# Graph network on one core: where scales, a weight split and a bias are computed around the batches of three tiles

**Trace summary.** How to read it: one execution, slowest core, us unless ns; L and a number is a source line. 1 busy time by engine, 2 the same in 40 slices (tenths; PEclk the granted TensorE clock), 3 DMA queues, 4 the chain that set the end, 5 groups by cost and what they waited for, 6 DMA issues and landing times.

```text
span 2124.1 us, 34652 instructions
## 1 busy us (share of the span) xinstructions
PE 2078.3 (98%) x12749; PEld 1292.0 (61%) x12749; DVE 1416.2 (67%) x3210; ACT 921.3 (43%) x1289; POOL 913.4 (43%) x1106
## 2 busy tenths in 40 slices
PE   7999999999999999999999999999999999999997
PEld 4666666656666666666566666666666556656664
DVE  8989754344777788777877676565566647865552
ACT  4444454443545554443445554333344433334331
POOL 3222158724333321265544555443346622437662
PEclk9999999999999999999999999999999999999999
DMA  5998999995999989998787766566789837766552
GB/s 184 234 223 199 220 211 175 170 191 165 224 227 228 244 228 228 224 228 205 261 304 246 216 192 188 181 245 220 268 322 328 245 104 232 233 224 216 194 194 102
DMA packets 342287, 463.14 MB, mean 218 GB/s; under 512 B 238067, under 2 KB 238265, under 8 KB 341990
## 3 DMA queue, kind: packets, MB, share of 16 engines
q1 hardware_dynamic: 301750, 288.23, 53.2%
q0 software_dynamic: 40368, 172.69, 26.8%
HBM read 235.03 MB, written 179.98 MB: 195 GB/s over the span
## 4 chain that ended last, share of the span: by engine, by line
PE 88%; DVE 5%; DMA 3%; issue 2%; POOL 1%; ACT 1%; SPq 0%; POOLq 0%; DVEq 0%; ACTq 0%
PE ps_h L1168 68%; PE ps_h L1192 11%; PE ps_z L1128 4%; PE ps_e L1271 1%; PE ps_e L1272 1%; PE ps_e L1261 1%; PE ps_e L1262 1%; DMA row_in_wide<-rows,pos_agg 1%; DVE bn L1358 1%; DMA row_x<-in_x,perm_x 1%; DMA res<-x_rows 0%; DVE z_lo L1424 0%; DMA edge_mem<-rows,sorted_dst_i 0%; DVE pre L1380 0%; DVE pre L1384 0%
## 5 line engine op out<-in xcount | busy, mean ns | idle before, releaser
L1168 PE MATMUL ps_h<-w_hi,x_keep 128*128 128x384 f16 x2808 | 582.0, 326 | 2.2 <-issue 2.2
L1168 PEld LDWEIGHTS ps_h<-w_hi,x_keep 128*128 128x128 f16 x2808 | 273.5, 98 | 178.3 <-issue 3.4
L1168 PE MATMUL ps_h<-w_hi,z_hi 128*128 128x384 f16 x1452 | 356.0, 327 | 0.4 <-DVE w_lo L1348 0.4
L1168 PE MATMUL ps_h<-w_lo,z_hi 128*128 128x384 f16 x1452 | 355.8, 327 | 0.0
L1168 PE MATMUL ps_h<-w_hi,z_lo 128*128 128x384 f16 x1452 | 355.4, 327 | 0.0
L1168 PE MATMUL ps_h<-w_lo,x_keep 128*128 128x384 f16 x1404 | 342.9, 326 | 0.0
L984 ACT ACTIVATE row_wide<-ps_h,grow 128x768 f32<-128x768 f32 x159 | 142.9, 899 | 363.3 <-PE ps_h L1168 361.9
L1424 DVE TENSOR_TENSOR z_lo<-ps_z,z_hi 128x768 f16<-128x768 f32 x121 | 115.4, 953 | 200.5 <-ACT z_hi L997 199.9
L799 POOL TENSOR_SCALAR veps<-mv 128x1 f32<-128x1 f32 x158 | 48.0, 304 | 449.0 <-DVE mv L1361 446.2
L1168 PEld LDWEIGHTS ps_h<-w_lo,z_hi 128*128 128x128 f16 x1452 | 142.5, 98 | 94.8 <-issue 1.4
L1168 PEld LDWEIGHTS ps_h<-w_hi,z_lo 128*128 128x128 f16 x1452 | 142.4, 98 | 94.6 <-issue 1.0
(11 more groups left out here) (268 smaller groups left out, 3638.6 us busy)
## 6 DMA issues: line engine op xcount, KB each, us to landing
rows<-row_wide SPq DMA_DIRECT2D x159, 384.0 KB
rows<-row_wide SPq DMA_DIRECT2D x40, 385.5 KB
row_in_wide<-in_x SPq DMA_DIRECT2D x40, 384.0 KB, 4.2
row_in_wide<-rows SPq DMA_DIRECT2D x40, 384.0 KB, 4.9
x_rows<-pre SPq DMA_DIRECT2D x40, 384.0 KB, 4.5
res<-x_rows SPq DMA_DIRECT2D x40, 384.0 KB, 4.8
pure_rows<-row_wide SPq DMA_DIRECT2D x39, 384.0 KB
row_in_wide<-pure_rows SPq DMA_DIRECT2D x39, 384.0 KB, 5.2
```

The source lines that it names most:

```text
L1168: last = nc.tensor.matmul(ps_h[s][:, a, 0:HALF], zp[:, c, :], wp[:, c, a * HALF:(a + 1) * HALF], start=(c == 0 and zp is zh and wp is hi), ...
```

**Starting point.**

- median of 3 runs: 2132.59 us (2122.58 to 2132.97)
- the profiled execution: 2125.84 us, span 2124.1 us
- PE busy: 2078.3 us, 98% of the span
- DVE busy: 1416.2 us, 67%
- ACT busy: 921.3 us, 43%
- POOL busy: 913.4 us, 43%
- DMA: 195 GB/s over the span

**Task.**

```python
h = jnp.maximum(_layernorm(x, axis=-1), 0.0)
h = jax.nn.relu(gat_conv(h, src, dst, W1, att_src1, att_dst1, b1, n))
x = x + gat_conv(h, src, dst, W2, att_src2, att_dst2, b2, n)     # x1 below
h = jnp.maximum(_layernorm(x, axis=-1), 0.0)
h = jax.nn.relu(gcn_conv(h, W3, b3, src, dst, n))
x = x + gcn_conv(h, W4, b4, src, dst, n)
# gcn_conv: h = x @ W; out = segment_sum(h[src] * (dinv[src] * dinv[dst])[:, None], dst) + b
# all W are 768 x 768, float32
```

**Modification.**

- The scales of the chain (`chain_scales`) are computed 17 windows later, in the last window ahead of the first batch. The six products with the identity that turned b3 there are replaced by a transfer of 768 single values, issued earlier.
- Of W4's six chunks three are split in the first windows of layer 3, as before, and three at windows 19 to 21 of that stage, in the first batch; the order of the chunks is 4, 5, 3, 0, 1, 2.
- For the mixed tiles of layer 4, ScalarE multiplies the gathered rows by `dinv` in place (`scale_rows`), and VectorE adds the bias and finds the maximum in one operation instead of two.
- For batches 0, 5 and 8, GpSimd no longer adds layer 4's bias to the kept `x1`; VectorE adds it to the result, in one more operation for each tile.

The diff, without the allocation of semaphores and some of the counting:

```diff
@@ -76,6 +76,7 @@
 BESIDE_CROSSED = 88
 SECOND_CROSSED = 124
 THREE = 3
+FIRST_BATCHES = (0, 5, 8)
 BATCHES_CROSSED = (1, 2, 3, 4, 6, 7)
 KEEP = 6
 
...
@@ -181,10 +182,15 @@
             t.in_slot = t.li % 2
             t.in_count = next_of("in", t.by_pool, t.in_slot)
         t.x1_before = per.get(("x1", t.zs), 0)
+        if t.layer == 4:
+            t.mx = number(t, "mx") if t.mixed else None
         if t.layer == 3:
             t.x = number(t, "x")
             if t.chain:
                 t.c = number(t, "c")
+                t.by_vector = t.batch in FIRST_BATCHES
+                if not t.by_vector:
+                    t.bp = number(t, "bp")
             else:
                 t.x1_count = next_of("x1", t.zs)
     for t in seq:
...
@@ -284,6 +290,8 @@
     max_at = {2: TURNED + 4, 3: W3_AT + 2 + 2 * KC, 4: begin["2m"] + 14}
 
     W4_AT = W3_SPLIT + KC + 1
+    w4_order = (4, 5, 3, 0, 1, 2)
+    w4_split_at = {begin["3"] + k: n for n, k in enumerate((0, 1, 2, 19, 20, 21))}
     assert W4_AT + 3 + 2 * KC <= max_at[4]
     assert W3_AT + 1 + 2 * KC > EDGES[1] + 2 * ET and max_at[3] + 1 < W3_SPLIT
 
...
@@ -716,6 +725,9 @@
                 if n == 3:
                     sp.wait_ge(att_ready, FREE - PURE + MIXED)
                 sp.dma_start(bias_bc[n][:, :], row_of(bias[n])).then_inc(bias_loaded[n], 16)
+                if n == 2:
+                    with nc.allow_non_contiguous_dma(reason="768 single values"):
+                        sp.dma_start(b3_turned[:, 0, :], bias[3].rearrange("(m p) -> p m", p=P)).then_inc(b3_loaded, 16)
 
             def load_atts():
                 sp.dma_start(atts_bc[:, :], row_of(att_src[1])).then_inc(atts_loaded, 16)
...
@@ -834,13 +846,13 @@
                     pool.wait_ge(row_stored[s], v)
 
             def add_bias(t):
-                if t.c == 0:
+                if t.bp == 0:
                     pool.wait_ge(bias_loaded[4], 16)
                 x_read(pool, t)
                 nc.gpsimd.tensor_tensor(x1_keep[t.c % KEEP][:, :], x1_keep[t.c % KEEP][:, :], bias_bc[4][:, :], ALU.add).then_inc(x1_biased, 1)
 
             def store_result(t):
-                if t.chain:
+                if t.chain and not t.of.by_vector:
                     pool.wait_ge(x1_used, t.r + 1)
                 else:
                     pool.wait_ge(res_ready, t.rr + 1)
...
@@ -911,7 +923,7 @@
                 if w - 1 in last_at:
                     last_store(last_at[w - 1])
                 for t in due(w):
-                    if t.chain:
+                    if t.chain and not t.by_vector:
                         add_bias(t)
 
             def sqrt_degree():
...
@@ -1022,6 +1034,11 @@
                     nc.scalar.activation(z[t.zs][:, :], input_of(t)[:, :], ACT.Relu,
                                          scale=shrink[t.s8][:, 0:1]).then_inc(z_ready, 1)
 
+            def scale_rows(t):
+                act.wait_ge(pool_loaded[t.in_slot], t.in_count * 16)
+                rows = row_in[t.in_slot][:, :]
+                nc.scalar.activation(rows, rows, ACT.Copy, scale=dinv[:, t.pos:t.pos + 1]).then_inc(rows_scaled, 1)
+
             def make_half(t):
                 if ago := t.half_ago:
                     act.wait_ge(half_crossed[ago.cross_slot], ago.cross_count * 16)
...
@@ -1051,6 +1068,9 @@
                     upper_parts(t)
                 if gat and not first and now is not None:
                     weights(now + h0)
+                for t in due(w + 2):
+                    if t.layer == 4 and t.mixed:
+                        scale_rows(t)
                 for t in due(w + 1):
                     make_z(t)
                     if t.crossed:
...
@@ -1106,9 +1126,11 @@
                 if w == 0:
                     for c in range(KC):
                         split_w(1, c)
-                for layer, first in ((2, TURNED + 6), (3, W3_SPLIT), (4, begin["3"])):
+                for layer, first in ((2, TURNED + 6), (3, W3_SPLIT)):
                     if first <= w < first + KC:
                         split_w(layer, w - first)
+                if w in w4_split_at:
+                    split_w(4, w4_order[w4_split_at[w]])
                 window(w)
 
 
...
@@ -1160,7 +1182,7 @@
                 hi, lo = w_hi[w_of[t.layer]], w_lo[w_of[t.layer]]
                 for c in range(KC):
                     if t.g == first_use[t.layer]:
-                        pe.wait_ge(w_ready, (t.layer - 1) * KC + c + 1)
+                        pe.wait_ge(w_ready, (t.layer - 1) * KC + (c + 1 if t.layer < 4 else KC))
                     if t.chain and t.part == 0:
                         pe.wait_ge(z4_lo_ready, t.batch * KC + c + 1)
                     for zp, wp in ((zh, hi), (zh, lo), (zl, hi)):
...
@@ -1343,8 +1365,8 @@
                     V.tensor_scalar(sc[:, 0:1], sc[:, 2:3], 1.0 / UP_LN, None, ALU.mult)
                 V.reciprocal(sc[:, 3:4], sc[:, 2:3]).then_inc(w_scaled, 1)
 
-            def low_w(layer, c):
-                dve.wait_ge(w_hi_ready, (layer - 1) * KC + c + 1)
+            def low_w(layer, c, n=None):
+                dve.wait_ge(w_hi_ready, (layer - 1) * KC + (c if n is None else n) + 1)
                 V.scalar_tensor_tensor(w_lo[w_of[layer]][:, c, :], w_part(c), w_scale[:, layer - 1, 3:4],
                                        w_hi[w_of[layer]][:, c, :], ALU.mult, ALU.subtract).then_inc(w_ready, 1)
 
...
@@ -1398,15 +1420,10 @@
                 if t.pn in first_of.values():
                     dve.wait_ge(bias_loaded[t.layer - 1], 16)
                 if t.layer == 4 and t.mixed:
-                    V.scalar_tensor_tensor(pre[s][:, :], rows[:, :], dinv[:, t.pos:t.pos + 1], b[:, :],
-                                           ALU.mult, ALU.add).then_inc(in_used, 1)
-                    dve.wait_ge(in_used, t.k + 1)
-                    V.tensor_reduce(top[s4][:, :], pre[s][:, :], AX_X, ALU.max).then_inc(top_found, 1)
-                    dve.wait_ge(top_found, t.pos - FREE + 1)
-                else:
-                    V.tensor_tensor_reduce(pre[s][:, :], rows[:, :], b[:, :], 1.0, -FAR, ALU.add, ALU.max,
-                                           top[s4][:, :]).then_inc(in_used, 1)
-                    dve.wait_ge(in_used, t.k + 1)
+                    dve.wait_ge(rows_scaled, t.mx + 1)
+                V.tensor_tensor_reduce(pre[s][:, :], rows[:, :], b[:, :], 1.0, -FAR, ALU.add, ALU.max,
+                                       top[s4][:, :]).then_inc(in_used, 1)
+                dve.wait_ge(in_used, t.k + 1)
                 V.tensor_scalar(topc[s4][:, :], top[s4][:, :], TINY, 1.0 / UP, ALU.max, ALU.mult).then_inc(top_kept, 1)
                 dve.wait_ge(top_kept, t.top + 1)
                 V.reciprocal(shrink[s4][:, :], topc[s4][:, :]).then_inc(shrink_ready, 1)
...
@@ -1428,7 +1445,7 @@
                     m = 2 * t.part + a
                     dve.wait_ge(z4_hi_ready, t.batch * KC + m + 1)
                     if t.batch == 0 and m == 0:
-                        dve.wait_ge(w_ready, 4 * KC)
+                        dve.wait_ge(w_ready, 3 * KC + 3)
                     V.tensor_tensor(z4_lo[:, m, :], z4_f[a], z4_hi[:, m, :], ALU.subtract).then_inc(z4_lo_ready, 1)
 
             def att_of_rows(t):
...
@@ -1446,9 +1463,7 @@
             def chain_scales():
                 dve.wait_ge(bias_loaded[3], 16)
                 sc = chain_sc
-                for m in range(KC):
-                    step(V.tensor_tensor_reduce(e_prod[:, 0:P], bias_bc[3][:, m * P:(m + 1) * P], ident[:, :], 1.0, 0.0, ALU.mult, ALU.add,
-                                                b3_turned[:, 0, m:m + 1]))
+                dve.wait_ge(b3_loaded, 16)
                 step(V.tensor_reduce(sc[:, 0:1], bias_bc[3][:, :], AX_X, ALU.max, apply_absolute_value=True))
                 step(V.scalar_tensor_tensor(sc[:, 1:2], w_scale[:, 2, 1:2], float(D), sc[:, 0:1], ALU.mult, ALU.add))
                 step(V.tensor_scalar(sc[:, 2:3].bitcast(I32), sc[:, 1:2].bitcast(I32), EXPONENT, None, ALU.bitwise_and))
...
@@ -1469,14 +1484,16 @@
 
                 to = res[t.res_slot]
                 if t.chain:
-                    dve.wait_ge(x1_biased, t.of.c + 1)
+                    if not t.of.by_vector:
+                        dve.wait_ge(x1_biased, t.of.bp + 1)
                     dve.wait_ge(h_ready, t.hr + 1)
                     wait(dve, res_stored[t.res_slot], t.res_before * 16)
                     wait(dve, base_stored[t.res_slot], t.base_before * 16)
                     rows = to[:, 0:D].rearrange("p (a n) -> p a n", a=2)
                     V.scalar_tensor_tensor(rows, psum_pair(ps_h[t.slot]), chain_sc[:, 5:6], pair(x1_keep[t.of.c % KEEP]),
                                            ALU.mult, ALU.add).then_inc(x1_used, 1)
-                    return
+                    if not t.of.by_vector:
+                        return
                 else:
                     dve.wait_ge(row_ready, t.er + 1)
                     dve.wait_ge(x1_loaded[t.res_slot], t.x1_loads * 16)
```

(19 more changed lines are left out.)

**Outcome.** Change in run time: -0.31%.

| | before | after |
|---|---|---|
| median of 12 runs | 2130.11 us (2122.58 to 2134.66) | 2121.43 us (2117.30 to 2132.71) |
| the profiled execution's span | 2124.1 us | 2116.8 us |

The ratio after to before is 0.9969 (95% interval 0.9954 to 0.9983), about 6.6 us of 2130. That is the size that was forecast, but only in part from the places that were forecast.

The account below looks back on a forecast made before the run. TensorE was taken to bound nearly the whole span; gains of 2.9 + 1 + 3 + 1 less a charge of 1, about 7 us off 2132.6, gave 2126 us, between 2115 and 2135.

Parts of the forecast that it names:

- That TensorE is the limit and only its stalls can be won back: Nearly the whole span: TensorE bounds it, so only stretches where it waits for a prepared tile can be won back.
- Step one: Around 1030 us: moving the chain's scales removes TensorE's wait, credited with 2.9 us plus 1 us of backlog.
- Step two: Last mixed tiles of layer 4: one VectorE pass and one GpSimd addition less; 3 us credited of 5.3 us idle.
- The share of that step that was put down to GpSimd's bias addition: Mixed-row preparation: a 3.00 us pass beside GpSimd's 1.81 us addition; removing addition and one pass saves about 3 us together.
- Batch 5, credited with 1 us together with batch 0: Batches 0 and 5: the change to their bias additions may give 1 us more.
- The charge of 1 us for VectorE's extra additions and the later splits: VectorE's nine extra bias additions fall in its idle time; 1 us charged for them and the later W4 splits.
- The feared wait of ScalarE for a late gather: Most of 20 mixed windows: ScalarE delays the previous tile's z, 1 us each, ending at 2146 us; slower: chance 0.08.

**Why the prediction hit the total and missed two of its steps.**

The main cause of the measured gain is the scaling of the mixed rows by ScalarE, which takes one of VectorE's two passes away. With that part alone the kernel ran at a ratio of 0.9971 (0.9955 to 0.9986) to the kernel before, the whole change at 0.9969 (0.9954 to 0.9983). In the six traces of kernels that contain it, TensorE's work at the mixed tiles ends 4.2 to 6.6 us sooner (5.6 in the changed kernel), against 0.8 us in the one that has only the bias part; of 5.3 us of idle time, 0.0 to 2.7 us are left. The times alone do not rank the parts: with VectorE's bias additions alone the kernel ran at 0.9979 (0.9964 to 0.9994), and the two intervals overlap.

- **That TensorE is the limit and only its stalls can be won back** held. Its instructions are the same in both kernels, and the difference changes only at stalls and where the clock fell to half behind one.
- **Step one, 3.9 us from the moved scales, missed.** It credited the whole wait of 2.9 us behind the chain's scales and 1 us more. Their removal shortened that wait to 1.15 us, but the tile after it waited 3.3 us instead of 1.3 us, so that the two waits came to 4.4 us against 4.2 us before. From 1025 to 1050 us the kernel was 1.1 us faster all the same, because the clock did not fall to half behind the first wait; in a second trace of the same kernel it did fall, the waits were 4.1 us, and the stretch took 0.1 us longer than before the change. The next limit stood in the trace of before: the chain of VectorE's preparation hung on a gather of x that GpSimd issued only after it had waited for layer 2's rows to be stored (2.75 us in the changed kernel) and had issued two edge gathers. With that one gather issued first, the waits of this stretch, 4.4 us, vanished, and the kernel ran at 0.9944 (0.9923 to 0.9965). With it issued first and the scales and splits in their old windows, a wait of 1.0 us stood there. So the move is worth about 1 us once the gather is early, by one trace of each, and no gain in the total could be measured from it: with scales and splits moved back the changed kernel ran at 0.9958 (0.9943 to 0.9972). Scales and splits were not moved one without the other. The Trainium skill (PSUM — Partial Sum Buffer, Engine vs sequencer instructions) states that GpSimd's queue is strictly first in, first out; the trace agrees, with the x gather at 1029.54 us behind the wait that held GpSimd until 1026.33 us.
- **Step two, 3 us at the mixed tiles, had the right place and part of the right mechanism, and was too small.** The forecast credited one VectorE pass and one GpSimd addition less. The term measured 5.6 us: 3.7 us of idle time, the rest mostly the clock, which after the wait of 2.89 us had been granted at half (1.2 instead of 2.4 GHz) for a while, so that 36 matmuls took 6.81 instead of 5.85 us and six transposes 1.51 instead of 0.84 us. The row itself is hardly ready sooner after its gather, since a ScalarE pass of 0.94 us and a VectorE pass of 0.95 us stand in place of two VectorE passes of 1.02 and 0.95 us. But with one VectorE pass less the next gather, which in GpSimd's program stands behind waits for VectorE, is issued sooner (7.56 instead of 8.60 us after a preparation ahead of it).
- **The share of that step that was put down to GpSimd's bias addition brought nothing by itself.** Preparing a row had taken 3.00 us beside the addition. With the additions of three batches taken away alone, the same pass took 1.02 us, but both stalls stayed (2.65 and 3.53 us): the gather landed 2.7 us later than before, at 1878.5 us, and set the time. With the additions left in and one pass taken away, both stalls were gone, and the pass ran ahead of the addition. What the addition would cost with the gather as early as before is not shown. The Trainium skill (SBUF — State Buffer, Who interferes with whom) states that a VectorE instruction with two inputs in SBUF and a GpSimd instruction that reads SBUF exclude each other, the one that issues second being blocked. The trace agrees that one of them is held up (3.00 against 1.02 us; a VectorE subtraction with one input in PSUM kept its 0.96 us beside such an addition); by the records it was the pass, which started 0.36 us earlier, but starts on GpSimd are rough in the profile, so which of the two issued first is not shown.
- **Batch 5, credited with 1 us together with batch 0,** gave 2.0 us in the changed kernel and 1.6 us with the bias part alone: without an addition of 1.83 us in its way GpSimd issues the next gather of x at 1642.45 instead of 1644.53 us, and the wait for the edge sums fell from 1.8 to 0.4 us.
- **The charge of 1 us for VectorE's extra additions and the later splits** was not needed: at batch 0 VectorE had 31.19 instead of 26.56 us of work between 1160 and 1200 us, and TensorE was busy for all 40 us before and after.
- **The feared wait of ScalarE for a late gather** is real and rare. It showed as one wait of 0.9 us in the trace with the scaling alone and one of 0.2 us in the second trace of the changed kernel, far from 1 us in most of the 20 windows.

So the total, about 7 us forecast and 6.6 us measured by the ratio, was met by luck: a term of 3.9 us that came to 1.1 us in one trace of the changed kernel and to nothing in the other stood beside two of together 4 us that came to 7.6 us (5.6 and 2.0). A rise of 1.7 us near 1581 us, with the granted clock at 0.91 instead of 1.00 in that stretch, went the other way; it was there in both traces of the changed kernel and in the one with the scales moved back, and not in the other four, of which the one with the early gather contains the whole change. Whether the change causes it stays open, and so do two more things: what the moved scales are worth in the total, and why the scaling and the bias part, at 0.9971 and 0.9979 alone, together win no more than 0.9969 to 0.9972 in the changed kernel.

**What to carry to other kernels.**

Before crediting a wait, look for what the next tile waits for in the same trace, and count only the difference to that next limit; here it was one gather in the program of another engine, and a wait that fell from 2.9 to 1.2 us was followed by one that grew from 1.3 to 3.3 us. A single trace can make this look like a gain, since the clock falls behind one wait and not behind another; the idle times have to be compared too. A pass taken off the engine that frees a buffer can be worth more than its own time when the refill of that buffer is on the path. In an engine that works in order, transfers that wait for nothing belong ahead of those that wait for a stage to end.

**What was not expected of the hardware.**

The same idle time of TensorE did not always cost the same: a wait of 1.9 us in 1580 to 1600 us went with a granted clock of 1.00 in the kernel before and 0.91 in the changed one, where the matmuls behind it ran at half the clock for a time and 1.7 us were lost. A wait of 3.26 us in the changed kernel was followed by the full clock, and one of 2.89 us in the kernel before by half of it. And issuing one gather took GpSimd 1.05 us with VectorE idle, and 1.76 us beside a VectorE pass with both inputs in SBUF; that is not so beside every such pass (0.97 us for a gather at 1839.18 us with the scaling alone).
